# A 128-column memset behind each row gather on GpSimd in a graph-network kernel

## The chip, the cores and the metric

The kernel runs on one core of one Trainium2 chip. The metric is device time in microseconds (us). Three runs of the kernel before gave 2316.52, 2317.66 and 2317.79 us: the median is 2317.66 us. The engines are named as the profile names them: PE (matmuls), PEld (its weight loads), DVE (vector), ACT (scalar), POOL (GpSimd) and SP (issues plain DMAs). "L560" is line 560 of the kernel before; in the changed kernel the same gather is at L562.

## The reference

400,000 edges, sorted by destination, join 12,500 nodes of 128 features. Each edge takes its source node's row through one of two weight matrices (by edge type) plus a bias, and the messages are summed per destination. Then come the self term, a ReLU, the residual and a layer normalisation:

```python
Xs = X[src]
m_data = Xs @ W_data.T + b_data
m_ctrl = Xs @ W_control.T + b_control
msg = jnp.where((edge_types == 0)[:, None], m_data, m_ctrl)
agg = jax.ops.segment_sum(msg, dst, num_segments=X.shape[0])
out = agg + (X @ W_self.T + b_self)
x = _layernorm(x + relu(out), axis=-1)
```

## The kernel before, in words

The sums over edges are taken before the weights are applied: for each node and each edge type the kernel needs the sum of the source rows. It gets these sums in two ways, side by side.

Dense part: 88 blocks of 64 destination nodes. For a block the kernel builds a count matrix (how often each source occurs for each node and type) out of one-hot matrices: DVE makes the one-hots (L1136), PE multiplies them (`build`, L648), ACT copies the counts to SBUF (L860), and PE multiplies the counts with all of x, held in SBUF in three bf16 parts (`apply`, L664, 98 matmuls of 128 x 385 a block).

Gathered part: the edges behind tile 1395 (tiles of 128 edges). They are handled in 173 rounds (`PAIRS`) of 10 tiles. For each tile POOL issues one indirect DMA, the row gather (L560), which fetches the 128 source rows into a slot of the tile `rows`; POOL makes the descriptors of these DMAs itself. PE then multiplies the gathered rows with a one-hot matrix of the destinations (`gather_sums`, L630; L627 in the first 12 rounds, which gather rows in f32 straight from x). That makes 1730 row gathers, 120 of them in the first 12 rounds. Every eighth round or so POOL issues two more gathers for the keys of the next four dense blocks (L537, 44 in all).

The order of the work is written out by hand: each engine walks through the same numbered steps. One step has a build of 8 matmuls and an eighth of an apply (12 or 13 matmuls); every fourth step, with four left out on the way, also has the sums of a gather round. POOL's program has no steps: it runs through its gathers in order and waits only for semaphores. `rows` has 20 slots (`SLOTS`), two rounds of ten (`AHEAD` = 2), so that a round's first gather waits for `rows_used`, raised by PE at the end of the sums two rounds back. Inside a round three gathers also wait for `built`, PE's builds of that earlier round (`QUARTER`). PE waits for each slot's own semaphore (`gathered[slot]`) ahead of the matmul that reads it. The general branch at the end, which begins with a test of `flag`, does not run on these inputs.

Of the kernel before, what the change touches and what calls it, by code (L numbers as in the profile page):

```python
# [16 lines left out]
P = 128  # L17
D = 128
GT = 5
# [30 lines left out]
def gnn_resnorm(nc, x, src, dst, etype, w_data, b_data, w_ctrl, b_ctrl, w_self, b_self, out):  # L50
# [116 lines left out]
    with ctx:  # L167
        def sb(name, shape, dt=F32):
            return ctx.enter_context(nc.sbuf_tensor(name, shape, dt))

        def sem(name):
            return ctx.enter_context(nc.semaphore(name))
# [14 lines left out]
        hot = sb("hot", [P, 3, 2 * GT, 2 * WIN])  # L187
        hot_p = sb("hot_p", [P, 8, P, 2], BF16)
        hot_q = sb("hot_q", [P, 8, 2 * XBLOCKS, 2], BF16)
        src_t = sb("src_t", [P, GROUPS * GT], I32)  # L190
        key_t = sb("key_t", [P, GROUPS * GT])
        off_i = sb("off_i", [1, GROUPS], I32)
# [137 lines left out]
        keys_gathered = sem("keys_gathered")  # L330
        keys_ready = sem("keys_ready")
        gathered = [sem(f"gathered{i}") for i in range(SLOTS)]
        rows_ready = sem("rows_ready")
        hot_ready = sem("hot_ready")
        rows_used = sem("rows_used")
# [179 lines left out]
        @block.gpsimd  # L515
        def _(pool):
            pool.memset(ident[:, :], 0.0).then_inc(ident_zero, 1)
            pool.iota(part_i[:, 0:1], pattern=[[0, 1]], base=0, channel_multiplier=1).then_inc(iota_done, 1)
            pool.wait_ge(ident_zero, 1)
            pool.affine_select(out=ident[:, :], in_=ident[:, :], compare_op=ALU.not_equal, fill=1.0, base=0,  # L520
                               pattern=[[-1, P]], channel_multiplier=1).then_inc(ident_ready, 1)
            pool.iota(hot_i[:, :], pattern=[[TYPE_STEP, 2], [1, WIN]], base=0, channel_multiplier=0
                      ).then_inc(iota_done, 1)
            pool.iota(low_all, pattern=[[EPOCH_NODES, EPOCHS], [0, 2 * EPOCH]], base=WIN_0,
                      channel_multiplier=0).then_inc(iota_done, 1)
            pool.iota(iota_q[:, :], pattern=[[1, 2 * XBLOCKS]], base=0, channel_multiplier=0
                      ).then_inc(iota_done, 1)
            pool.iota(iota_i[:, :], pattern=[[2, 2], [4, 64], [1, 2]], base=0, channel_multiplier=0
                      ).then_inc(iota_done, 1)

            def gather_keys(g):

                pool.wait_ge(ptr_ready, g + 1)
                if g < 2:
                    pool.wait_ge(dkeys_written, 16 * (DKCH + 1 if g else 2))
                for h in range(2):
                    pool.indirect_dma_start(  # L537
                        out=key_raw[:, h, :], out_offset=None, in_=key_dram if g else key0_dram,
                        in_offset=bass.IndirectOffsetOnAxis(ap=key_at[:, h:h + 1], axis=1),
                    ).then_inc(keys_gathered, 16)  # L540

            pool.wait_ge(rows_ready, 1)
            for ps in range(PAIRS):
                if ps == 0:
                    pool.wait_ge(lists_stored, 2)
                if ps * 2 % P == 0 and ps > 0:
                    pool.wait_ge(lists_stored, 2 * (ps * 2 // P + 1))
                if ps >= AHEAD:
                    pool.wait_ge(rows_used, ps - AHEAD + 1)
                if ps == F32_ROUNDS:  # L550
                    pool.wait_ge(x3_stored, 16 * (XCH + 1))
                for i in range(2 * GT):
                    if ps >= AHEAD and i and QUARTER[i] != QUARTER[i - 1]:
                        n = gather_step[ps - AHEAD] + QUARTER[i]
                        if n < BATCHES:
                            pool.wait_ge(built, 2 * (n + 1))
                    slot = (2 * GT * ps + i) % SLOTS
                    col = (2 * ps + i % 2) * GT + i // 2
                    early = ps < F32_ROUNDS
                    pool.indirect_dma_start(  # L560
                        out=rows_f[:, slot, 0:D] if early else rows[:, slot, 0:ROW],
                        out_offset=None, in_=x if early else x3_dram,  # L562
                        in_offset=bass.IndirectOffsetOnAxis(ap=src_t[:, col:col + 1], axis=0),
                    ).then_inc(gathered[slot], 16)
                    if ps == 0 and i == 5:
                        gather_keys(0)
                if ps in key_round:
                    gather_keys(key_round[ps])

            pool.wait_ge(flag_ready, 1)  # L570
            general = pool.value_load(flag[0:1, 0:1], min_val=0, max_val=1)
            with pool.If(general > 0):
                pool.iota(iota_late, pattern=[[1, LW]], base=0, channel_multiplier=0).then_inc(iota_done, 1)
                with pool.Fori(0, TILES) as t:
                    pool.wait_ge(late_loaded, (t + 1) * 48)
                    pool.sem_inc(late_turn, 1)
                    pool.indirect_dma_start(
                        out=late_x, out_offset=None, in_=x,
                        in_offset=bass.IndirectOffsetOnAxis(ap=late_i[:, 0:1], axis=0),
                    ).then_inc(late_gathered, 16)  # L580
# [812 lines left out]
```

## Time and profile before

| | us |
|---|---|
| median of three runs | 2317.66 |
| the profiled execution, its own time | 2317.54 |
| its span, first to last instruction | 2315.8 |
| PE busy | 2228.7 (96%) |
| POOL busy | 1695.6 (73%) |
| DVE busy | 1275.6 (55%) |
| ACT busy | 1227.5 (53%) |

Busy time is the time inside an engine's instructions. Between two gathers of POOL the trace has an interval of about 0.30 us that belongs to no instruction; the views call it "issue" when nothing that they know of was waited for. It is not in POOL's 73%. The ends of PE's matmuls are modelled, so that its 96% also holds matmuls that overlap.

### The profile page before, as it was taken

What the parts mean: (1) busy time and instruction counts of PE and PEld (TensorE: products, weight loads), DVE (VectorE), ACT (ScalarE), POOL (GpSimd) and SP (SyncE); (2) the same over time, 40 slices, a digit from 0 to 9 for tenths busy, and PEclk for the clock granted to TensorE, in tenths of its full rate; (3) what the DMA queues carried; (4) which work ended last, traced back from release to release, by engine and by line L of the source; (5) the groups of instructions that cost most, each with busy time, mean ns of one, the idle gap of its engine ahead of it and who ended that gap; (6) DMA issues with size and microseconds to landing.
All of it is one profiled execution on the core that took longest, in us unless ns stands there. A gap on an engine that the chain in (4) does not pass through costs nothing.

```text
span 2315.8 us, 47819 instructions
## 1 busy us (share of the span) xinstructions
PE 2228.7 (96%) x17776; PEld 1288.7 (56%) x17776; DVE 1275.6 (55%) x4037; ACT 1227.5 (53%) x1997; POOL 1695.6 (73%) x1785
## 2 busy tenths in 40 slices
PE   3589999999999999999999999999999999999998
PEld 2356555555555555555555555555555555555555
DVE  8454555555554555556555555555555465555553
ACT  6345555555555555555555455555555455555553
POOL 6567776777777777777777777777777777777772
PEclk9899999999999999999999999999999999999999
DMA  8822332333333333333333333333333332333331
GB/s 216 260 58 73 84 88 77 86 86 89 86 85 86 85 86 88 87 84 88 85 86 88 84 89 84 86 84 87 87 85 88 86 88 84 86 86 85 88 88 38
DMA packets 150381, 211.42 MB, mean 91 GB/s; under 512 B 35299, under 2 KB 120726, under 8 KB 150148
## 3 DMA queue, kind: packets, MB, share of 16 engines
q0 software_dynamic: 83232, 170.57, 26.4%
q1 hardware_dynamic: 54177, 28.15, 4.5%
q10 hardware_dynamic: 12738, 9.60, 1.3%
q8 instruction: 145, 2.38, 0.4%
q14 instruction: 89, 0.72, 0.1%
HBM read 189.78 MB, written 18.41 MB: 90 GB/s over the span
## 4 chain that ended last, share of the span: by engine, by line
PE 85%; POOL 6%; DMA 3%; issue 3%; DVE 2%; SPq 1%; DVEq 0%; ACT 0%
PE apply_ps L664 56%; PE build L648 12%; PE sum_ps L630 6%; POOL rows L560 6%; PE misc L673 2%; PE misc L714 2%; DMA key_dram<-fin 2%; DMA rows<-x_dram,src_t 1%; PE misc L692 1%; PE misc L717 1%; PE misc L715 1%; PE misc L716 1%; PE misc L679 1%; PE misc L672 1%; PE misc L602 1%
## 5 line engine op out<-in xcount | busy, mean ns | idle before, releaser
L560 POOL DMA_INDIRECT rows<-x_dram,src_t x1610 | 1528.8, 950 | 497.1 <-issue 470.1
L860 ACT ACTIVATE cnt<-build 128x784 bf16<-128x784 f32 x1408 | 1082.5, 821 | 1012.8 <-PE build L648 988.9
L664 PE MATMUL apply_ps<-x,cnt 128*128 128x385 bf16 x8624 | 1546.5, 328 | 3.1 <-DVE sd L1211 3.1
L664 PEld LDWEIGHTS apply_ps<-x,cnt 128*128 128x128 bf16 x8624 | 848.8, 100 | 532.3 <-issue 41.2
L648 PE MATMUL build<-hot_q,hot_p 64*128 64x196 bf16 x5632 | 374.9, 250 | 27.0 <-ACT cnt L860 21.0
L1136 DVE TENSOR_TENSOR hot_q<-const_ps,key_pq 128x784 bf16<-128x784 bf16 x704 | 390.8, 555 | 0.0
L648 PEld LDWEIGHTS build<-hot_q,hot_p 64*128 64x128 bf16 x5632 | 205.9, 95 | 250.7 <-issue 225.2
L1181 DVE TENSOR_TENSOR acc_deg<-misc,acc_deg 2x32 f32 x346 | 62.0, 179 | 489.5 <-PE misc L673 379.9
L1136 DVE TENSOR_TENSOR hot_p<-const_ps,key_pq 128x512 bf16<-128x512 bf16 x704 | 291.4, 414 | 33.6 <-DVE acc L1183 20.4
L630 PE MATMUL sum_ps<-rows,hot 128*64 128x385 bf16 x1610 | 168.8, 331 | 9.2 <-DMA rows<-x_dram,src_t 9.0
L560 POOL DMA_INDIRECT rows<-in_x,src_t x120 | 122.3, 1019 | 62.0 <-issue 35.1
L1191 DVE TENSOR_TENSOR zg<-t_mask,sum_ps 128x2 f16<-128x2 f32 x161 | 25.2, 157 | 214.2 <-PE sum_ps L630 213.9
L1041 DVE TENSOR_TENSOR hot<-const_ps,key_t 128x640 bf16<-128x640 f32 (+1 forms) x173 | 140.9, 815 | 0.0
L630 PEld LDWEIGHTS sum_ps<-rows,hot 128*64 128x64 bf16 x1610 | 79.5, 108 | 92.0 <-issue 51.5
L1216 DVE SCALAR_TENSOR_TENSOR y_sb<-misc,x_u 128x128 f32<-128x128 f32 (+3 forms) x105 | 30.7, 292 | 156.3 <-PE misc L717 155.6
L1193 DVE TENSOR_REDUCE sg<-sum_ps 128x128 f32<-128x384 f32 x161 | 88.8, 552 | 0.0
L1183 DVE TENSOR_TENSOR acc<-misc,acc 128x64 f32 x346 | 77.9, 225 | 2.0 <-issue 2.0
L537 POOL DMA_INDIRECT key_raw<-key_dram,key_at x44 | 42.2, 958 | 21.5 <-issue 13.1
L673 PE MATMUL misc<-ident,sg 128*128 128x128 f32 x173 | 57.2, 331 | 0.0
L893 ACT ACTIVATE out_sb<-y_sb,shift,rstd 128x128 f32<-128x128 f32 (+3 forms) x105 | 51.2, 487 | 0.4 <-DVE shift L1229 0.4
L714 PE MATMUL misc<-w_t,x_t 128*128 128x128 f32 (+3 forms) x210 | 50.2, 321 | 0.1
L1211 DVE TENSOR_REDUCE sd<-apply_ps 128x128 f32<-128x384 f32 x88 | 48.5, 551 | 0.0
(182 smaller groups left out, 1011.5 us busy)
## 6 DMA issues: line engine op xcount, KB each, us to landing
rows<-x_dram,src_t POOLq DMA_INDIRECT x1610
x_dram<-x ACTq DMA_DIRECT2D x13, 672.0 KB
cnt<-in_x SPq DMA_DIRECT2D x13, 448.0 KB, 4.5
x_u<-in_x SPq DMA_DIRECT2D x43, 64.0 KB
out<-out_sb SPq DMA_DIRECT2D x43, 64.0 KB
key_dram<-fin SPq DMA_DIRECT2D x12, 196.5 KB, 4.0
x_u<-in_x SPq DMA_DIRECT2D x40, 53.5 KB
out<-out_sb SPq DMA_DIRECT2D x40, 53.5 KB
```

Of the source, the lines that this page charges most:

```text
L560: pool.indirect_dma_start(out=rows_f[:, slot, 0:D] if early else rows[:, slot, 0:ROW], out_offset=None, in_=x if early else x3_dram, in_of ...
L630: last = pe.matmul(sum_ps[part, 0:ROW + 1], hot_b[:, ps % 3, st, :], rows[:, slot, 0:ROW + 1], start=(j == 0), stop=(j == GT - 1))
L648: last = pe.matmul(build_ps[z][:, o:o + 2 * XBLOCKS], hot_p[half, slot, :, i], hot_q[half, slot, :, i], start=True, stop=True)
L664: last = pe.matmul(apply_ps[:, 0:385], cnt[:, k % 2, b, :], x3[:, b, 0:385], start=(b == 0), stop=(b == XBLOCKS - 1))
L673: pe.transpose(misc[:, 0:P], sg[:, ps % 2, 0:D], ident[:, :]).then_inc(misc_full, 1)
L714: pe.matmul(o, x_t[:, i % 2, 0:v.r], w_t[:, 0, :], start=True, stop=False)
L860: act.activation(o, i.rearrange("p h (m b) -> p b h m", b=XBLOCKS), ACT.Copy).then_inc(evacuated, 1)
L1041: dve.tensor_tensor(to[:, ps % 3, :, :], const_ps[:, HOT].unsqueeze(1).to_broadcast([P, 2 * GT, 2 * WIN]), keys.unsqueeze(2).to_broadcast( ...
L1136: last = dve.tensor_tensor(to[:, z:z + 2, :, :], table.unsqueeze(1).to_broadcast([P, 2, w, 2]), keys.unsqueeze(2).to_broadcast([P, 2, w, 2 ...
L1181: dve.tensor_tensor(dw, misc[0:2, P + 32 * g:P + 32 * g + 32], dw, ALU.add)
L1183: dve.tensor_tensor(aw, misc[:, 64 * g:64 * g + 64].rearrange("p (t w) -> p t w", t=2), aw, ALU.add).then_inc(acc_step, 1)
L1193: dve.tensor_reduce(sg[:, ps % 2, 0:D], sum_ps[:, 0:ROW].rearrange("p (k d) -> p d k", k=3), AX.X, ALU.add).then_inc(sg_ready, 1)
```

## The change

A new tile `spread` of 128 partitions by 128 f32 columns is added, and behind each of the 1730 row gathers POOL gets a memset of all of it. Each memset raises the semaphore `spread_done` by one; from the second on it first waits until the memset before it has raised it. Nothing reads `spread`. The key gathers get no memset.

```diff
+        spread = sb("spread", [P, 128])
...
+        spread_done = sem("spread_done")
...
                     ).then_inc(gathered[slot], 16)
+                    if ps or i:
+                        pool.wait_ge(spread_done, 2 * GT * ps + i)
+                    pool.memset(spread[:, :], 0.0).then_inc(spread_done, 1)
                     if ps == 0 and i == 5:
                         gather_keys(0)
```

On PE, DVE, ACT and SP the instructions and their order are the same in both kernels. On POOL, before, the end of round 12 stands so. It is the first round that gathers from the three-part copy of x; the two last gathers of the round, the two key gathers and the first gather of the next round:

```order
L560 DMA rows<-x_dram,src_t 128x384 [waits built]
L560 DMA rows<-x_dram,src_t 128x384
L537 DMA key_raw<-key_dram,key_at 128x192 [waits ptr_ready]
L537 DMA key_raw<-key_dram,key_at 128x192
L560 DMA rows<-x_dram,src_t 128x384 [waits rows_used]
```

The same place of POOL now:

```order
L562 DMA rows<-x_dram,src_t 128x384 [waits built]
L569 MEMSET spread 128x128 [waits spread_done]
L562 DMA rows<-x_dram,src_t 128x384
L569 MEMSET spread 128x128 [waits spread_done]
L539 DMA key_raw<-key_dram,key_at 128x192 [waits ptr_ready]
L539 DMA key_raw<-key_dram,key_at 128x192
L562 DMA rows<-x_dram,src_t 128x384 [waits rows_used]
```

No gather has moved past another; between each and the next instruction of POOL stands a memset, and each memset stands ahead of the wait of the gather that follows.

## Rows read from the trace of the kernel before

**Rows 1.** The page: its first line, and the chain that ended last, by engine.
```profile
span 2315.8 us, 47819 instructions
...
PE 85%; POOL 6%; DMA 3%; issue 3%; DVE 2%; SPq 1%; DVEq 0%; ACT 0%
```

**Rows 2.** Busy time in a stretch: length, each engine's busy us (instructions), PE clock, DMA.
```profile
200.00:2276.00 2076.00, 2066.32 (x16544) 1191.12 (x16540) 1143.36 (x3626) 1117.94 (x1818) 1566.68 (x1651) 1.00 0.31 86
```

**Rows 3.** Waits of POOL from 200 to 2276 us: total us, times, longest.
```profile
POOL rows L560 <- issue: 470.4, 1543, 0.3
POOL rows L560 <- PE build L648: 20.3, 66, 0.4
...
POOL rows L560 <- PE sum_ps L630: 6.8, 2, 4.5
```

**Rows 4.** Waits of PE in the same stretch, same columns.
```profile
PE sum_ps L630 <- DMA rows<-x_dram,src_t: 9.0, 12, 1.7
```

**Rows 5.** Timeline of POOL: start us, length us, instruction, idle before it.
```profile
201.14 0.95 POOL L560 DMA_INDIRECT rows<-x_dram,src_t  x1 [0.30 <-issue]
202.39 0.95 POOL L560 DMA_INDIRECT rows<-x_dram,src_t  x1 [0.30 <-issue]
```

**Rows 6.** Busy time of L560 alone from 126 to 2277 us.
```profile
126.00:2277.00 2151.00, 1585.51 (x1670) 1.00 0.31 85
```

**Rows 7.** Timeline of POOL, its first instructions.
```profile
0.26 0.10 POOL L1383 MEMSET const-float32-0.0<- 128x1 f32 x1 [0.26 <-issue]
0.28 0.10 POOL L1383 MEMSET const-float32-1.0<- 128x1 f32 x1
...
0.75 0.20 POOL L517 MEMSET ident<- 128x128 f32 x1 [0.29 <-POOLq L1383]
1.00 0.12 POOL L518 IOTA part_i<- 128x1 int32 x1
...
1.52 0.48 POOL L524 IOTA x<- 1x352 int32 x1
1.96 0.28 POOL L526 IOTA iota_q<- 128x196 int32 x1
```

**Rows 8.** POOL's sequencer at the key gathers' wait (L535): times in ns, starts.
```profile
L535 POOLq EVENT_SEMAPHORE  x2: 17/17/17, 16.2 to 122.8; - x2
```

**Rows 9.** Timeline of POOL, the sixth row gather.
```profile
20.27 1.14 POOL L560 DMA_INDIRECT rows<-in_x,src_t  x1 [0.30 <-issue]
```

**Rows 10.** Timeline of PE and POOL where a round's first gather waits for PE.
```profile
372.14 1.01 PE L630 MATMUL sum_ps<-rows,hot 128*64 128x385 bf16 x10
...
373.42 0.95 POOL L560 DMA_INDIRECT rows<-x_dram,src_t  x1 [4.53 <-PE sum_ps L630]
```

**Rows 11.** Timeline of POOL, its two longest waits behind the first gather.
```profile
94.64 0.95 POOL L560 DMA_INDIRECT rows<-in_x,src_t  x1 [13.53 <-PE build L648]
...
123.58 0.94 POOL L537 DMA_INDIRECT key_raw<-key_dram,key_at  x1 [8.40 <-DMA key_dram<-fin]
```

**Rows 12.** Timeline where PE waits for rows: a round's last gather, its matmul.
```profile
836.50 0.95 POOL L560 DMA_INDIRECT rows<-x_dram,src_t  x1 [0.30 <-issue]
...
839.53 0.35 PE L630 MATMUL sum_ps<-rows,hot 128*64 128x385 bf16 x1 [0.30 <-DMA rows<-x_dram,src_t]
```

**Rows 13.** Timeline of the last gather, and of the sums that read it.
```profile
2275.88 0.95 POOL L560 DMA_INDIRECT rows<-x_dram,src_t  x1 [0.30 <-issue]
...
2283.01 1.01 PE L630 MATMUL sum_ps<-rows,hot 128*64 128x385 bf16 x10
```

**Rows 14.** Timeline of PE: a short and a longer wait for rows.
```profile
737.21 0.35 PE L630 MATMUL sum_ps<-rows,hot 128*64 128x385 bf16 x1 [1.17 <-DMA rows<-x_dram,src_t]
...
1328.27 0.35 PE L630 MATMUL sum_ps<-rows,hot 128*64 128x385 bf16 x1 [1.74 <-DMA rows<-x_dram,src_t]
```

**Rows 15.** Busy time in the stretch behind the longer wait, columns as in rows 2.
```profile
1330.00:1333.40 3.40, 3.40 (x18) 1.45 (x17) 0.09 (x1) 1.28 (x4) 2.50 (x3) 0.51 0.33 91
```

**Rows 16.** Groups of DVE from 200 to 2276 us: count, busy us, mean ns, idle.
```profile
L1200 DVE COPY acc<-acc 128x320 f32<-128x320 f32 x20 | 6.9, 345 | 0.0
```

## The prediction

> **What bounds the kernel now.** I read the page first. The chain that ended last is 85% PE and 6% POOL [rows 1], and PE is 96% busy, so at first sight PE sets the time and an addition to POOL, 73% busy, should be free. The windows say the same of the long middle stage: PE is busy for 2066 of 2076 us there, POOL for 1567 [rows 2]. The waits of POOL say something else. Of the 1651 instructions that it starts in that stage, nearly all stand behind the same 0.30 us that no other engine ends: 1543 are put down to "issue", and the 66 put down to a build of PE sit idle for the same time each (20.3 us / 66 = 0.31) [rows 3]. Only two waits are real, 6.8 us together. The timeline shows the pattern: a gather of 0.95 us, 0.30 us, the next gather, one every 1.25 us [rows 5]. POOL therefore never rests. What looks like 27% idle is the interval between gathers, and the question is whether that interval can hold other work.
>
> PE waits for gathered rows in 12 places, 9.0 us in all [rows 4], and POOL waits for PE in two. The two engines are level: POOL needs 10 x 1.25 us for a round and PE spends as long on a round's steps. So a slower POOL has nearly no slack to use up.
>
> **Is the 0.30 us free?** If the interval were the time that POOL's sequencer needs to hand over the next gather, a memset could run inside it. The trace speaks against that. The sequencer's wait for the first key gathers, which stands behind six row gathers in the program, was taken at 16.2 us [rows 8], while the sixth row gather began at 20.27 [rows 9]: the sequencer had passed gathers that were still to run, so that each next gather was ready long before it started, and the 0.30 us came all the same. And where a gather really had to wait for PE, it began 0.27 us after the last matmul ended (372.14 + 1.01 to 373.42) [rows 10], with the engine empty. I read the interval as the gather's own beginning and end on POOL's cores, unnamed by the profile. Then a memset between two gathers adds its own time and hides under nothing.
>
> **The price of one memset.** The trace has no memset behind a gather, but it has a memset of exactly this shape, 128 x 128 f32, in the first microsecond: 0.20 us (0.205 before rounding) [rows 7]. Ordinary POOL instructions overlap a little at the joint: an IOTA that starts at 1.52 and takes 0.48 would end at 2.00, and the next starts at 1.96 [rows 7], so 0.04 us of the first is hidden. The bounds from below: a memset that hides wholly costs 0, and two 1-column memsets start 0.02 to 0.03 us apart [rows 7], the least that an instruction of this kind costs. From above: its whole time and one more gather interval, 0.205 + 0.30 = 0.505 us, if POOL starts afresh at each change of instruction. Below nothing I see no way: the gather's 1.25 us would have to shrink, and its two parts are constant in the rows. I take the memset's time less the joint, 0.205 - 0.045 = 0.16 us, the value nearest to a row of the same shape.
>
> The Trainium skill ("Perfetto Trace Analysis", section "GPSIMD Engine Instruction") says that a GpSimd instruction's span in a profile should not be trusted, and that consecutive starts are the thing to measure. From the ident memset to the next instruction that is 1.00 - 0.75 = 0.25 us [rows 7]; the sum by that rule stands among the rivals.
>
> **The wait** on `spread_done` costs nothing: it is for the memset one gather earlier, over by more than a gather's 0.95 us. Queued behind it are the next gather and everything after on POOL, and behind those PE; but only if the memset before were late, which it cannot be with a gather in between. The joint is also unhurt by the sequencer: while one memset waits, the gather ahead of it is still running, and the next can follow in that time.
>
> **What is hidden.** Up to 126 us POOL waits for others: 13.53 us for a build and 8.40 us for the keys in DRAM, which end when PE and the DMAs are ready [rows 11]. The 60 memsets up to there, 60 x 0.16 = 9.6 us, fall ahead of these waits and shorten them. From 126 us on there are 1670 row gathers [rows 6]. Their memsets come to 1670 x 0.16 = 267 us. Against that stand the two real waits, 6.8 - 2 x 0.3 = 6 us, and the lead at the end: the last gather ends at 2276.83 and its sums start at 2283.01 [rows 13], 6.2 us later, while rows can be used about 2.1 us after their gather's end (837.45 to 839.53) [rows 12], so 4 us. Sum: 267 - 10 = +257 us. Everything behind the last sums, 2283 to the end at 2316, stays.
>
> The profiled execution took 2317.54 us (span 2315.8), 0.1 us under the median, so the two may be used alike: 2317.5 + 257 = 2575 us.
>
> PE becomes the engine that waits: about 1.6 us in each round of ten. Its clock may suffer. After a wait of 1.74 us [rows 14] the granted clock was 0.51 of 2.4 GHz for 3.4 us [rows 15], that is 1.2 GHz and 1.7 us of lost work; after 1.17 us [rows 14] it did not fall. Where it falls, PE loses about what it would have waited, and POOL still sets the pace. I add nothing for it.
>
> The Trainium skill ("SBUF — State Buffer", section "Who interferes with whom") has a rule against this change: a DVE copy in a two-port mode and a GpSimd instruction shut each other out of a shared port. By that rule a memset could wait for such a copy, 345 ns each here [rows 16]; that group is 6.9 us in all, so the sum would grow by less than 7 us for it, and no row of before shows a memset that waited.
>
> **Rivals.**
>
> 1. Hidden after all. The 0.30 us is a hand-over in which POOL's cores stand still, and the memset (0.205 us) fits inside. For it: the interval is the same 0.30 us whatever gather follows. Against it: rows 8 and 9. It decides if a memset delays the next gather by less than 0.01 us (10 + 4.6 us over 1670): then the time is 2317.5, not slower. If it hides but for the least spacing of 0.03 us, it is 2317.5 + 50 - 10 = 2358.
>
> 2. The full price. The memset costs its whole 0.205 us, or the 0.25 us from its start to the next start. For it: the change from one kind of instruction to another is not seen in the rows with the 0.04 us overlap. Against it: those rows do overlap. Times: 2317.5 + 342 - 10 = 2650, or 2317.5 + 417 - 10 = 2725.
>
> 3. A fresh start each time. Gather and memset never overlap, and the memset has an interval of its own like a gather's: 0.42 us (0.16 + 0.27, the start after a wait in rows 10) to 0.505. Times: 2317.5 + 701 - 10 = 3009 to 2317.5 + 843 - 10 = 3151. For it: gathers never overlap one another. Against it: the short instructions of rows 7 follow each other without an idle interval.
>
> **How the numbers follow.** Forecast (0.10 to 0.19 us a memset, 2475 to 2625): 0.60. Rival 1: 0.11, of which 0.05 within 0.2% (4.6 us, about what a measurement here can tell). Rival 2: 0.20. Rival 3: 0.07. Faster by some path that I don't see: 0.02. The predicted time is the likeliest case's, 2575. The range goes from 2440 (0.08 us, a memset half hidden) to 2760 (0.27 us, just over rival 2); it leaves out rivals 1 and 3 and the faster case, 0.20 together. Faster 0.02, same 0.05, slower 0.93.
>
> **What would show it.** The row gathers still take 0.95 us each, but start about 1.41 us apart, with a memset of some 0.2 us between; a round takes 14.1 us. POOL's waits for PE sums vanish. PE's waits for gathered rows grow from 9 us to some hundreds, one per round, and the chain that ended last is now mostly POOL's gathers and memsets. PE's granted clock falls in places to 0.5. I am wrong if the gathers still start 1.25 us apart (rival 1), or if intervals of 0.3 us stand on both sides of a memset (rival 3).

## The result, and the profile after

The changed kernel takes 2452.56 us (median of 8 runs, 2451.61 to 2454.97) against 2317.77 us before (8 runs). The ratio is 1.0583, with a 95% interval of 1.0571 to 1.0594: slower by 135 us. The forecast was +257 us, 2575 us, with a range of 2440 to 2760. The direction and the place, POOL's chain of gathers, were right. The step that a memset between two gathers hides under nothing was wrong: the price of one memset was about half of what I took. The time lies outside the likeliest case (2475 to 2625) and 13 us above the range's lower edge, which I had set at a memset half hidden; that the range held it is owed to that edge and not to the working.

The page now has another chain. First its first line, then the chain's shares by engine and by line, which answer to [rows 1]:

```profile
span 2451.8 us, 49549 instructions
...
POOL 54%; PE 29%; issue 9%; DMA 5%; DVE 2%; SPq 1%; DVEq 0%; ACT 0%; POOLq 0%
POOL rows L562 43%; PE apply_ps L669 19%; POOL spread L569 10%; PE build L653 4%; DMA rows<-x_dram,src_t 3%; PE sum_ps L635 2%; DMA key_dram<-fin 1%; POOL key_raw L539 1%; PE misc L678 1%; PE misc L719 1%; PE misc L697 0%; DMA x<-in_edge_type 0%; PE misc L684 0%; PE misc L722 0%; PE misc L720 0%
```

PE has gone from 85% to 29% of the chain, POOL from 6% to 54%. The timeline of POOL in the middle of the program (start us, length us, instruction, idle before it), which answers to [rows 5]:

```profile
999.15 0.95 POOL L562 DMA_INDIRECT rows<-x_dram,src_t  x1 [0.16 <-issue]
1000.10 0.22 POOL L569 MEMSET spread<- 128x128 f32 x1
1000.49 0.95 POOL L562 DMA_INDIRECT rows<-x_dram,src_t  x1 [0.16 <-issue]
1001.44 0.22 POOL L569 MEMSET spread<- 128x128 f32 x1
1001.83 0.95 POOL L562 DMA_INDIRECT rows<-x_dram,src_t  x1 [0.16 <-issue]
```

Here is the whole result. The gather is nearly as long as before (median 0.955 against 0.949 us). By the profile the memset begins at the instant at which the gather ends, takes 0.22 us, and the next gather starts 0.16 us behind it, not 0.30. From gather to gather it is 1.34 us (1000.49 to 1001.83); before it was 1.25. The memset's 0.22 us pushed out 0.14 us of the interval, and 0.086 us are left as its price: 0.22 + 0.16 - 0.30 us and the 0.006 us by which the gather is longer. The medians of the spacing from 200 to 2200 us say the same: 1.340 against 1.254, where gathers follow gathers. (The expectations below take 0.087 us.) POOL's waits from 200 to 2412 us, which answer to [rows 3] (total us, times, longest):

```profile
POOL rows L562 <- issue: 261.3, 1573, 0.3
...
POOL rows L562 <- PE build L653: 6.2, 37, 0.3
POOL rows L562 <- PE sum_ps L635: 1.3, 2, 0.9
```

The two real waits for PE's sums have shrunk from 6.8 to 1.3 us. PE's waits in the same stretch, its matmuls' and its weight loads', which answer to [rows 4]:

```profile
PE sum_ps L635 <- DMA rows<-x_dram,src_t: 85.8, 96, 2.8
```
```profile
PEld sum_ps L635 <- DMA rows<-x_dram,src_t: 130.2, 147, 3.0
```

PE's matmuls waited for gathered rows in 12 places and now do in 96. The end, which answers to [rows 13]:

```profile
2414.82 0.95 POOL L562 DMA_INDIRECT rows<-x_dram,src_t  x1 [0.17 <-issue]
...
2418.92 1.01 PE L635 MATMUL sum_ps<-rows,hot 128*64 128x385 bf16 x10
```

The lead of the last gather over its sums fell from 6.2 us to 3.2 (2415.77 to 2418.92); I had it fall to 2.1. The sum by the prediction's own steps with the measured price is 1670 x 0.086 - 10 = +134 us, against the measured +135. So one term of the sum was mis-sized, and the experiments ask why the price is 0.086 us and not 0.16.

### The profile page after: what moved, and what is told of

The parts are those of the page before. It is cut to its first block, busy times and chain, and to the rows that moved or that the text cites. A ratio compares the mean times of both kernels' runs of the same rounds, so it can differ in the third digit from the quotient of the medians.

```text
span 2451.8 us, 49549 instructions
## 1 busy us (share of the span) xinstructions
PE 2285.1 (93%) x17776; PEld 1306.9 (53%) x17776; DVE 1276.3 (52%) x4037; ACT 1227.5 (50%) x1997; POOL 2089.7 (85%) x3515
## 4 chain that ended last, share of the span: by engine, by line
POOL 54%; PE 29%; issue 9%; DMA 5%; DVE 2%; SPq 1%; DVEq 0%; ACT 0%; POOLq 0%
POOL rows L562 43%; PE apply_ps L669 19%; POOL spread L569 10%; PE build L653 4%; DMA rows<-x_dram,src_t 3%; PE sum_ps L635 2%; DMA key_dram<-fin 1%; POOL key_raw L539 1%; PE misc L678 1%; PE misc L719 1%; PE misc L697 0%; DMA x<-in_edge_type 0%; PE misc L684 0%; PE misc L722 0%; PE misc L720 0%
## 5 line engine op out<-in xcount | busy, mean ns | idle before, releaser
L569 POOL MEMSET spread<- 128x128 f32 x1730 | 384.7, 222 | 1.0
L635 PE MATMUL sum_ps<-rows,hot 128*64 128x385 bf16 x1610 | 204.0, 334 | 86.7 <-DMA rows<-x_dram,src_t 85.8
L635 PEld LDWEIGHTS sum_ps<-rows,hot 128*64 128x64 bf16 x1610 | 87.9, 108 | 204.5 <-DMA rows<-x_dram,src_t 130.2
```

The lines of the kernel that those rows point to most:

```text
L569: pool.memset(spread[:, :], 0.0).then_inc(spread_done, 1)
L635: last = pe.matmul(sum_ps[part, 0:ROW + 1], hot_b[:, ps % 3, st, :], rows[:, slot, 0:ROW + 1], start=(j == 0), stop=(j == GT - 1))
```

## The experiments

Three theories stood at the start: A, the memset's last 0.1 us overlaps the next gather's beginning; B, 0.14 us of the interval stand free for whatever fits; C, the 0.087 us are a fixed price of one more instruction and one more wait. The run of before beside them took 2313.4 to 2315.3 us on the chips that they ran on; each ratio is to that.

### One column

```diff
-        spread = sb("spread", [P, 128])
+        spread = sb("spread", [P, 1])
```


> The memset behind each row gather covers 1 column instead of 128. Theory A (the memset runs on POOL's cores one after the other with the gathers, but its last 0.1 us, in which its writes are confirmed, overlaps the next gather's beginning; price 0.087 us at 128 columns, 0.83 ns for each column): 127 columns less are 0.106 us less, so the price is 0.087 - 0.106, nothing or a little below, gathers 1.23 to 1.25 us apart, time 2295 to 2318 us. Theory B (0.14 us of the interval between gathers stand free, whatever fits there costs nothing): exactly nothing, gathers 1.253 us apart, 2317 us. Theory C (the 0.087 us are a fixed price of one more instruction and one more semaphore wait on POOL, and the columns are hidden): gathers 1.34 us apart, about 2450 us.

Measured: 2315.30 us against 2315.28, ratio 1.0000 (0.9991 to 1.0009). POOL's timeline:

```profile
1000.97 0.94 POOL L562 DMA_INDIRECT rows<-x_dram,src_t  x1 [0.19 <-issue]
1001.91 0.12 POOL L569 MEMSET spread<- 128x1 f32 x1
1002.22 0.94 POOL L562 DMA_INDIRECT rows<-x_dram,src_t  x1 [0.19 <-issue]
```

1730 more instructions, 1729 more waits, and no cost: the gathers start 1.25 us apart. Theory C fell. The interval is 0.31 us (0.12 + 0.19), the old one: the memset sits inside it. Theory A's overlap alone would have brought the gathers to 1.234 us apart (1.340 - 0.106); they stay at 1.25, so a least interval holds as well. At 32 columns and more A and B give nearly the same times, and no run below parts them there.

### 512 columns

```diff
-        spread = sb("spread", [P, 128])
+        spread = sb("spread", [P, 512])
```


> The memset behind each row gather covers 512 columns instead of 128. Theories A and B: 384 columns more at 0.83 ns are 0.32 us more for each gather, gathers 1.66 us apart, 2452 + 1670 x 0.32 = 2986 us. Theory C: the columns begin to show only where they outgrow the interval of 0.30 us; 512 columns take about 0.53 us, so the price is 0.23 to 0.32 us, gathers 1.48 to 1.57 us apart, 2690 to 2840 us.

Measured: 2982.81 us, ratio 1.2887 (1.2864 to 1.2911).

```profile
1001.45 0.95 POOL L562 DMA_INDIRECT rows<-x_dram,src_t  x1 [0.17 <-issue]
1002.40 0.54 POOL L569 MEMSET spread<- 128x512 f32 x1
1003.11 0.95 POOL L562 DMA_INDIRECT rows<-x_dram,src_t  x1 [0.17 <-issue]
```

Spacing 1.66 us, as A and B had it: 384 columns more cost 0.32 us, 0.83 ns each. The 0.16 to 0.17 us ahead of the gather are the same as with 128 columns.

### Two memsets

```diff
-        spread = sb("spread", [P, 128])
+        spread = sb("spread", [P, 2, 128])
...
-                    if ps or i:
-                        pool.wait_ge(spread_done, 2 * GT * ps + i)
-                    pool.memset(spread[:, :], 0.0).then_inc(spread_done, 1)
+                    for z in range(2):
+                        if ps or i:
+                            pool.wait_ge(spread_done, 2 * (2 * GT * ps + i) - 1 + z)
+                        pool.memset(spread[:, z, :], 0.0).then_inc(spread_done, 1)
```


> Two memsets of 128 columns, into two halves of a wider tile, behind each row gather. Theories A and B: the first costs 0.087 us as now, the second its spacing from the first, 0.13 us (0.028 + 0.106) to 0.175 us (0.22 less the overlap of 0.045), gathers 1.47 to 1.52 us apart, 2452 + 1670 x 0.13 to 0.175 = 2670 to 2745 us. Theory C: the second costs the same fixed 0.087 us, 2597 us.

Measured: 2683.43 us, ratio 1.1594 (1.1573 to 1.1615).

```profile
1000.64 0.95 POOL L562 DMA_INDIRECT rows<-x_dram,src_t  x1 [0.16 <-issue]
1001.59 0.36 POOL L570 MEMSET spread<- 128x128 f32 x2
1002.12 0.95 POOL L562 DMA_INDIRECT rows<-x_dram,src_t  x1 [0.16 <-issue]
```

Two memsets together take 0.36 us, not 0.44: the second starts 0.14 us behind the first (0.36 - 0.22) and overlaps its last 0.08 us. The second costs 0.141 us a gather (median spacing 1.477 us, against 1.336 in the next run, which has one memset and ran on the same chip); the first costs 0.085 (1.336 against 1.251 with one column). So a memset of 0.22 us already loses 0.08 us at a joint with another memset, where I had taken 0.045 us from a pair of IOTAs [rows 7].

### Four tiles in turn

```diff
-        spread = sb("spread", [P, 128])
+        spread = sb("spread", [P, 4, 128])
...
-                    if ps or i:
-                        pool.wait_ge(spread_done, 2 * GT * ps + i)
-                    pool.memset(spread[:, :], 0.0).then_inc(spread_done, 1)
+                    m = 2 * GT * ps + i
+                    if m >= 4:
+                        pool.wait_ge(spread_done, m - 3)
+                    pool.memset(spread[:, m % 4, :], 0.0).then_inc(spread_done, 1)
```


> As the changed kernel, but the memsets go round four tiles of 128 columns, and each waits for the memset four gathers back instead of the one before. Theories A and B: the wait was over long before, nothing changes, 2452 us within 0.2%, gathers 1.340 us apart. Theory C, in the form that the wait holds up POOL's sequencer: gathers come back to between 1.25 and 1.34 us, 2320 to 2440 us.

Measured: 2447.48 us, ratio 1.0576 (1.0560 to 1.0593), against 1.0583 (1.0571 to 1.0594) with one tile; the gathers start 1.336 us apart. A wait for the memset one gather back costs nothing that can be seen beside one for the memset four back.

### 32 and 64 columns

```diff
-        spread = sb("spread", [P, 128])
+        spread = sb("spread", [P, 32])
```


> The memset covers 32 columns. Theory B (between two gathers 0.14 us of the memset's own length cost nothing, whatever is longer shows in full; gathers are never closer than about 1.25 us): the memset takes 0.118 + 31 x 0.00083 = 0.144 us, which is just free: gathers 1.25 to 1.257 us apart, within 0.3% of before. Theory L (no kink: the price rises evenly from 1 column, 1.250 us apart, to 128 columns, 1.338): gathers 1.272 us apart, 1670 x 0.0186 - 10 = +21 us.

Measured: 2324.02 us, ratio 1.0042 (1.0029 to 1.0056), 10.6 us; spacing 1.257 us.

```profile
1001.06 0.95 POOL L562 DMA_INDIRECT rows<-x_dram,src_t  x1 [0.17 <-PE build L653]
1002.01 0.14 POOL L569 MEMSET spread<- 128x32 f32 x1
1002.32 0.95 POOL L562 DMA_INDIRECT rows<-x_dram,src_t  x1 [0.17 <-issue]
```

This is nearer to theory B than to L, which had +21 us, but not nothing as B had it: the interval is still 0.31 us (0.14 + 0.17), while the gather is a little longer than with one column (median 0.952 against 0.946 us). These 6 ns are the whole price: 1670 x 0.006 = 10 us. The slack of 10 us is not given back here. POOL still waits for PE's sums from 200 to 2276 us (total us, times, longest), and the last gather is still 6.0 us ahead of its sums:

```profile
POOL rows L562 <- PE sum_ps L635: 6.5, 3, 3.5
```

With 64 columns (the same edit):

> The memset covers 64 columns. Theory B (0.14 us of its length free): it takes 0.170 us, price 0.03 us, gathers 1.28 us apart, 1670 x 0.03 - 10 = +40 us. Theory L (even rise from 1 to 128 columns): gathers 1.295 us apart, +58 us.

Measured: 2360.17 us, ratio 1.0201 (1.0185 to 1.0217), +47 us.

```profile
1001.25 0.17 POOL L569 MEMSET spread<- 128x64 f32 x1
1001.58 0.95 POOL L562 DMA_INDIRECT rows<-x_dram,src_t  x1 [0.16 <-issue]
1002.53 0.17 POOL L569 MEMSET spread<- 128x64 f32 x1
```

The spacing is 1.281 us, B's 1.28 and not L's 1.295, and from here on it rises by 0.8 to 0.9 ns a column (to 1.340 at 128, 1.656 at 512). Two floors describe all these rows: a gather starts no sooner than 0.30 us behind the end of the gather before it, and no sooner than 0.16 us behind the end of a memset of 32 columns and more. They cross where a memset is about 0.14 us long, at 32 columns. Beside the floors there are the 6 ns by which a gather behind such a memset is longer.

### Three short memsets

```diff
-                    if ps or i:
-                        pool.wait_ge(spread_done, 2 * GT * ps + i)
-                    pool.memset(spread[:, :], 0.0).then_inc(spread_done, 1)
+                    for z in range(3):
+                        if ps or i:
+                            pool.wait_ge(spread_done, 3 * (2 * GT * ps + i) - 2 + z)
+                        pool.memset(spread[:, z:z + 1], 0.0).then_inc(spread_done, 1)
```


> Three memsets of 1 column each behind every row gather. Theory B (what counts is the time from the gather's end to the end of the last memset, 0.14 us of it free): they start 0.028 us apart, so they end 0.118 + 0.056 = 0.174 us behind the gather, price 0.03 us, gathers 1.285 us apart, +45 us. Rival (only written columns cost; short instructions are free in any number): as before, gathers 1.25 us apart.

Measured: 2339.01 us, ratio 1.0108 (1.0093 to 1.0124), +26 us; spacing 1.268 us.

```profile
1000.76 0.17 POOL L570 MEMSET spread<- 128x1 f32 x3
1001.08 0.95 POOL L562 DMA_INDIRECT rows<-x_dram,src_t  x1 [0.15 <-issue]
```

This lies between the two: three instructions are not free, but they cost 0.017 us and not 0.03. They end 0.17 us behind the gather, and the next gather starts 0.15 us later, not 0.16. The floor behind a memset is thus only near 0.16 us; theory B was right in kind and off by 0.01 us in size.

### Memsets in the first six rounds alone

```diff
-                    if ps or i:
-                        pool.wait_ge(spread_done, 2 * GT * ps + i)
-                    pool.memset(spread[:, :], 0.0).then_inc(spread_done, 1)
+                    if ps < 6:
+                        if ps or i:
+                            pool.wait_ge(spread_done, 2 * GT * ps + i)
+                        pool.memset(spread[:, :], 0.0).then_inc(spread_done, 1)
```


> Memsets of 128 columns behind the 60 row gathers of the first six rounds alone. The prediction's step that these fall ahead of POOL's waits for PE and for the keys and cost nothing: the same as before within 0.2%. Rival (no cover there): 60 x 0.087 = +5.2 us, 0.23%.

Measured: 2315.76 us against 2313.39, ratio 1.0008 (0.9999 to 1.0017). The rival's 1.0023 lies outside: most of what the first 60 memsets take is covered by POOL's early waits. The trace of the changed kernel shows the cover: the wait that was 13.53 us long [rows 11] is 7.79 us there.

### Less work on PE, without and with the memset

The kernel before and the changed kernel, both with this edit, which leaves out half of each large matmul's columns:

```diff
-                    last = pe.matmul(apply_ps[:, 0:385], cnt[:, k % 2, b, :], x3[:, b, 0:385],
+                    last = pe.matmul(apply_ps[:, 192:385], cnt[:, k % 2, b, :], x3[:, b, 192:385],
```


> The kernel before with the large matmuls (apply) over columns 192 to 384 only, which leaves out half of the sums of the dense blocks; no memset. Theory P (POOL's gathers set the pace, PE is level with them): POOL's rounds stay as they are, 1670 gathers from 126 us on at 1.2525 us and 40 key gathers end at 2268 us, and about 26 us follow: 2296 us, 20 us less than before, from POOL's two waits, the lead and the shorter end. Rival (PE sets the pace): PE's 1547 us of apply fall by a third or more, the time falls by hundreds of us to below 2000.

Measured: 2295.33 us, ratio 0.9919 (0.9902 to 0.9935). PE's busy time fell from 2228.7 to 1793.1 us, and the time by 19 us. PE's waits from 200 to 2200 us in this run, then POOL's:

```profile
PE sum_ps L630 <- DMA rows<-x_dram,src_t: 292.8, 290, 4.9
```
```profile
POOL rows L560 <- issue: 432.2, 1419, 0.3
POOL rows L560 <- PE build L648: 42.0, 138, 0.3
...
POOL rows L560 <- PE sum_ps L630: 0.9, 3, 0.3
```

POOL set the pace in the kernel before, to within these 19 us, 96% busy PE or not: PE's time went into waits for rows, and POOL went on gather by gather, with no wait longer than its 0.30 us.

> The changed kernel (memset of 128 columns behind each gather) with the same half of the large matmuls left out. Theory P: no slack is left on PE's side, so the memset's price shows in full, 1670 x 0.087 = 145 us more than the run without memset, 2441 us; and only some 10 us less than the changed kernel with the whole work. Rival (a part of the 135 us is PE's: its waits and its lower granted clock): the changed kernel gains much more from less work on PE, 30 us or more.

Measured: 2441.11 us, ratio 1.0550 to the kernel before as it is (1.0532 to 1.0567), and 145.8 us more than the run without memset. Expected were 145 us. With PE out of the way the memset's price shows in full; with PE's whole work it was 135 us, so the slack comes to 11 us, about the 10 us of the prediction.

### Behind every second gather

```diff
-                    if ps or i:
-                        pool.wait_ge(spread_done, 2 * GT * ps + i)
-                    pool.memset(spread[:, :], 0.0).then_inc(spread_done, 1)
+                    if i % 2 == 0:
+                        if ps or i:
+                            pool.wait_ge(spread_done, GT * ps + i // 2)
+                        pool.memset(spread[:, :], 0.0).then_inc(spread_done, 1)
```


> A memset of 128 columns behind every second row gather, all of PE's work. Theory P with the price of 0.087 us and a slack of 10 us that counts once: 835 x 0.087 - 10 = +63 us, 2378 us. Rival (the slack comes back in each round, since PE gets ahead between two memsets): clearly less than +50 us; rival (a price for each round that PE waits in): more than +75 us.

Measured: 2379.71 us, ratio 1.0287 (1.0270 to 1.0304), +65 us where 63 were expected. In one timeline both intervals stand side by side:

```profile
1000.23 0.95 POOL L562 DMA_INDIRECT rows<-x_dram,src_t  x1 [0.17 <-issue]
1001.49 0.95 POOL L562 DMA_INDIRECT rows<-x_dram,src_t  x1 [0.30 <-issue]
1002.43 0.22 POOL L570 MEMSET spread<- 128x128 f32 x1
1002.82 0.95 POOL L562 DMA_INDIRECT rows<-x_dram,src_t  x1 [0.17 <-issue]
```

From gather to gather 1.26 us without and 1.33 us with a memset. Both rivals fell: the price goes with the number of memsets, and the slack does not come back in each round. The 6 ns show here in one trace: the gathers behind a memset have a median of 0.952 us, those behind a gather 0.946.

## Why the prediction was right or wrong, point by point

- *POOL, 73% busy, is the engine that never rests.* Right. Shown by the run with less PE work: 436 us of PE's busy time taken away moved the time by 19 us.
- *The 0.30 us is the gather's own beginning and end, and a memset hides under nothing.* This is the step that failed. By the profile's lengths 0.14 us of a memset hide at every width tried from 32 columns to 512, and a 1-column memset hides wholly. The evidence that I read was right, but answers another question: [rows 8, 9] show that the sequencer had run ahead, so that the interval isn't the sequencer's wait for the next gather. They don't show that POOL's cores are taken all through it. Rival 1, the memset that hides, was half true.
- *The price of one memset, 0.205 - 0.045 = 0.16 us.* Mis-sized; measured 0.086 us. The memset's length was about right, 0.22 us behind a gather. The joint was not: the two IOTAs overlap by 0.045 us, two memsets by 0.08 us, and a memset between two gathers by 0.14 us, for it starts at the gather's end without an interval and lets the next start after 0.16 us. I had taken the joint of one pair of instructions for that of all. A whole 0.14 us off each of 1670 memsets is 234 us; my joint allowed for 75.
- *The wait costs nothing.* Right (one column with its wait is free, and four tiles in turn take the same within the intervals).
- *The first 60 are hidden, 10 us of slack, then the full price.* Right for the changed kernel, by the run with early memsets alone, the one with less PE work and the one with every second memset. But the slack is no constant. The price (the median spacing less the 1.251 us of the run with one column) times 1670 is 10, 28 and 50 us for 32 columns, three short memsets and 64 columns, where 10.6, 26 and 47 were measured: 0 to 3 us came off. With four tiles in turn and with 512 columns it was 142 and 676 us, where 132 and 668 were measured, 10 and 8 off. Why a small price leaves most of the slack unused no run shows.
- *PE waits, its clock suffers, POOL still sets the pace.* Right in kind. The size was not: PE's matmuls wait 86 us for rows in 96 places, where I had some hundreds of us and a wait in every round; PE's busy time grew by 56 us (2228.7 to 2285.1). Behind one wait of 2.47 us PE's granted clock was at 1.2 GHz (0.50), as behind the wait in [rows 14, 15]; PE's timeline, then the windows (length, each engine's busy us, granted clock, DMA):

```profile
1513.71 0.53 PE L635 MATMUL sum_ps<-rows,hot 128*64 128x385 bf16 x1 [2.47 <-DMA rows<-x_dram,src_t]
```
```profile
1514.00:1517.00 3.00, 3.00 (x16) 1.55 (x16) 1.43 (x4) 1.87 (x4) 2.52 (x5) 0.50 0.23 66
```

  The run with less PE work, with the memset, had its price in full at a mean granted clock of 0.887 (its profiled execution), so the lower clock is not what the change costs.
- *The shared port.* I had less than 7 us for it by the rule of the Trainium skill ("SBUF — State Buffer", section "Who interferes with whom"). The trace agrees: of 1730 memsets 16 are longer than 0.24 us, by 1.6 us in all, and a DVE copy, cast or tensor-scalar instruction overlaps each of the 16 in time. My bound was not well drawn: it counted one group of copies, and the other copies and tensor-scalar instructions of DVE in that stretch come to some 60 us more.
- *Rivals 2 and 3.* Both fell: the price is below the memset's whole time. The Trainium skill's advice to time GpSimd instructions by consecutive starts ("Perfetto Trace Analysis", section "GPSIMD Engine Instruction") holds where the pair is a pair of memsets: they start 0.144 us apart, the second costs 0.141 us, and its span says 0.22. The pair that I measured, the ident memset and an IOTA 0.25 us later, was no such pair. Rival 3's lower price was added up wrong: 0.16 + 0.27 is 0.43 us, not 0.42, which makes 3026 us of 3009; it changes nothing.

What stays open is what fills the 0.14 us and the 0.16 us, and why a gather behind a memset is 6 ns longer. One account: if a memset's last 0.08 us overlap whatever follows, a gather starts 0.24 us (0.16 + 0.08) after POOL's cores are free, near the 0.27 us behind the end of a wait for PE [rows 10]. No run separates this from other accounts. The spacing of the gathers is the firm measurement; how it is shared out between memset and interval rests on the starts and ends that the profile gives POOL's instructions.

## What to carry to other kernels

An engine whose instructions follow each other at one fixed distance, with an interval that nothing ends, can be at its limit whatever its busy share says, as POOL was at 73%; take work off the engine that looks full and see whether the time moves. Such an interval need be neither free nor full: here a short instruction hid in it wholly and a longer one in part, and the price has to be read at the joint of that very pair of instructions. Once the price is measured, a change on the engine that sets the pace is count times price, less the slack that can be read at its real waits and at its lead over the consumer; with a small price less of that slack came off here.

## What the runs showed of the hardware that was not expected

Behind an indirect gather, a GpSimd memset of one f32 column on 128 partitions cost nothing that could be measured (ratio 1.0000, 0.9991 to 1.0009), one of 32 columns 0.006 us (10.6 us in all), and each further column about 0.8 ns (0.32 us for 384). A gather behind a memset of 128 columns took 0.952 us, one behind another gather 0.946 (medians of one trace, a memset behind every second gather). Memsets of one column start 0.028 us apart, those of 128 columns 0.144 us apart, though each is 0.11 or 0.22 us long in the profile.
